# Building the stack's constant rows on another engine, and copying them ahead of the first stacking batch

## The chip, the cores and the metric

One Trainium2 chip, of which the kernel uses one core. The metric is the device time of one execution in microseconds, the median of the runs of a kernel. The engines are named as in the profile: PE (TensorE matmul, with its weight loads as PEld), DVE (VectorE), ACT (ScalarE), POOL (GpSimd) and SP (SyncE, which here only issues DMAs). [...]

## The reference, cut to what matters

A decoder layer over 4 sequences of 256 positions with width 512: causal self-attention with 32 heads of 16, then a cross-attention with 32 query heads over 64 context rows, then a routed feed-forward layer, each followed by a residual and a layer norm. The change lies in the self-attention:

```python
qkv = hidden_states @ qkv_w + qkv_b
q, k, v = jnp.split(qkv, 3, axis=-1)          # 32 heads of 16
q = _rope(q, cos, sin); k = _rope(k, cos, sin)
scores = jnp.einsum('bqhd,bkhd->bhqk', q, k) * scale
scores = scores + (1.0 - causal) * MASK_VAL   # MASK_VAL = -66504
probs = jax.nn.softmax(scores, axis=-1)
ctx = jnp.einsum('bhqk,bkhd->bqhd', probs, v).reshape(b, s, e)
return ctx @ out_w + out_b
```

## The kernel before

Every fp32 product is made from a high and a low part of both operands (high times high, high times low, low times high). Weights and inputs are split so when they arrive: one engine copies the high part, another subtracts it from the raw value.

**Projection stage** (about 39 to 111 us of the span). The 1024 positions are eight tiles t of 128. For each tile PE runs three products of 12 matmuls (queries, keys, values; a run of 36 matmuls in the trace is the last third of tile t and the first two thirds of tile t + 1, with the transposes of the tile before in between). The raw tile comes by `x_load(t)` from SP's queue into one of two buffers, ACT (`x_high`) copies the high part, POOL (`minus`) makes the low part, and only then may PE begin the tile (`x_lo`). DVE adds the bias and rotates (`project`), PE transposes the result (`turn_qk`), ACT (`qk_high`, line 593) and DVE (`qk_low`, line 962) split it into `cpt`, which holds two sequences ("batches" b of two tiles) at a time.

**Stacking.** The attention products read their operands from `stk`, where each head has 53 rows: 16 high, 16 low, 5 constant rows and 16 more. The three groups of 16 rows are copied from `cpt` to `stk` by DMA, 24 DMAs for a batch (`stack_batch`, line 264), all issued by SP. The 5 constant rows carry the causal mask and a place for the softmax shift. POOL builds them once for one corner of `stk` (`const_rows`, lines 412 to 424: a scale of one column, then per half a row of 8x128 values, a memset of 8x128, and twice two rows of 4x128; for two partition ranges, `par` 0 and 1), between its low parts of tiles 2, 3 and 4. SP then copies them to the rest of `stk` with 6 DMAs (line 282), each of 5 partitions.

**What orders the work around the change.** SP's queue is a list in program order: inputs, `x_load(2)` to `x_load(5)`, the 24 DMAs of batch 0 with `x_load(6)` and `x_load(7)` among them, the 6 constant DMAs, the 24 DMAs of batch 1, `wout`, and later batches 2 and 3, which wait for the attention to free their places. `cpt` has two places, so ACT's `qk_high` of tile 4 waits for all of batch 0 to have landed (`d_stk[0]`), and that of tile 6 for all of batch 1 (`d_stk[1]`). Behind `qk_high` of tile 6, ACT has the softmax shifts and the exponentials of the attention, and DVE has `qk_low` of tile 6 ahead of the row maxima (`score_max`, line 979) of the second attention step.

**Attention stage** (about 111 to 280 us): 32 items of 4 heads. PE computes scores of item k (`natural`, line 1445), transposed scores of item k - 2 (`turned`, line 1473), values of item k - 3 (line 1489), with the last transposes of tiles 6 and 7 between the first items. PE waits for all constant rows (`d_crow`) ahead of the first item.

```python
            for t in range(2, 6):
                x_load(t)
            sp.wait_ge(qk_hi, 4)
            sp.wait_ge(qk_lo, 4)
            stack_batch(0, between)
            sp.wait_ge(crow_done, 14)
            const_rows(0)
```

Of the kernel before, what the change touches and what calls it, by code (L numbers as in the profile page):

```python
# [18 lines left out]
ALU = mybir.AluOpType  # L19
ACT = mybir.ActivationFunctionType  # L20
AX = mybir.AxisListType
F32 = mybir.dt.float32
# [3 lines left out]
P = 128  # L26
# [3 lines left out]
H, D = 32, 16  # L30
# [8 lines left out]
MASK_A, MASK_B = -1632.0, 163.0  # L39
# [6 lines left out]
def decoder_layer(nc, xT, x, ctxT, mask, wqkv, qkvb, wout, outb, wqT, wkT, wvT, woT, qn, kn,  # L46
                  gateT, baseT, baseb, loraAT, loraB, rope, ident, causal, order, out):
    with ExitStack() as ctx:
        base_at = 16512

        def at(name, kb, shape, dt):

            return nc.alloc_sbuf_tensor_at(name, shape, dt, offset=base_at + int(kb * KB))

        def sem(name):
            return ctx.enter_context(nc.semaphore(name))
# [7 lines left out]
        identf = at("identf", c0, [P, P], F32)  # L64
# [9 lines left out]
        small = at("small", c0 + 2, [P, 256], F32)  # L74
# [19 lines left out]
        stk = at("stk", 110, [P, 2, 2, 4, 4, SEQ], F32R)  # L94
# [49 lines left out]
        d_const, d_ctx, d_wo, d_f, d_crow, d_bias = map(  # L144
            sem, ("d_const", "d_ctx", "d_wo", "d_f", "d_crow", "d_bias"))
# [8 lines left out]
        consts_ready, dve_consts = sem("consts_ready"), sem("dve_consts")  # L154
        ctx_hi, ctx_lo, kv_hi, kv_lo = map(sem, ("ctx_hi", "ctx_lo", "kv_hi", "kv_lo"))
# [3 lines left out]
        w_hi, w_lo, x_hi, x_lo = map(sem, ("w_hi", "w_lo", "x_hi", "x_lo"))  # L159
        qkv_mm, qkv_free, rope_step, rope_done = map(sem, ("qkv_mm", "qkv_free", "rope_step", "rope_done"))  # L160
        crow_done, qk_tr, qk_hi, qk_lo = map(sem, ("crow_done", "qk_tr", "qk_hi", "qk_lo"))
# [20 lines left out]
        NCONST = 8  # L182
# [26 lines left out]
        def turned_bank(t, a):  # L209

            return 7 if t == NT - 1 else (4 if t == NT - 2 else 6) + a

        def rotated(t):

            return qlast if t == NT - 1 else qrot
# [20 lines left out]
        def _(sp):  # L236
# [17 lines left out]
            def x_load(t):  # L254
                sp.wait_ge(x_lo, t - 1)
                sp.wait_ge(x_hi, t - 1)
                sp.dma_start(xraw[:, t % 2], xT[t]).then_inc(d_x[t % 2], 16)

            def stack_rows(b, par, hp, group):

                rows = slice(D * (2 * hp + par), D * (2 * hp + par + 1))
                row = 64 * par + (0, D, 2 * D + 5)[group]
                pieces = (slice(0, 4, 2), slice(0, 4, 3), slice(1, 3))[group]
                sp.dma_start(stk[row:row + D, 1 - b % 2, :, hp, :, :].bitcast(F32).rearrange("p a c k -> p a (c k)"),  # L264
                             cpt[rows, b % 2, pieces, :, :].bitcast(F32).rearrange("p a c k -> p a (c k)")
                             ).then_inc(d_stk[b], 16)

            def stack_batch(b, third=None):

                for n in range(6):  # L270
                    group = n // 2
                    for hp, par, g in ((n % 2, 0, group), (2 + n % 2, 1, (group + 1) % 3),
                                       (2 + n % 2, 0, (group + 1) % 3), (n % 2, 1, group)):
                        stack_rows(b, par, hp, g)
                    if third and n % 2 == 1:
                        third(n // 2)

            def const_rows(slot):
                for par in range(2):
                    own = slice(64 * par + 2 * D, 64 * par + 2 * D + 5)  # L280
                    for half in range(1 - slot, 2):
                        sp.dma_start(stk[own, slot, :, 2 * half:2 * half + 2].bitcast(F32)
                                     .rearrange("p a h c k -> p a (h c k)"),
                                     stk[own, 0, :, 0:2].bitcast(F32).rearrange("p a h c k -> p a (h c k)")
                                     ).then_inc(d_crow, 16)
# [2 lines left out]
                if n < 2:  # L288
                    x_load(6 + n)

            for t in range(2, 6):
                x_load(t)
            sp.wait_ge(qk_hi, 4)
            sp.wait_ge(qk_lo, 4)
            stack_batch(0, between)
            sp.wait_ge(crow_done, 14)
            const_rows(0)
            sp.wait_ge(w_hi, 3)
            sp.wait_ge(w_lo, 3)
            sp.wait_ge(v_mm, 4)  # L300
            const_rows(1)
            sp.wait_ge(qk_hi, 8)
            sp.wait_ge(qk_lo, 8)
            stack_batch(1)
# [62 lines left out]
        def _(pool):  # L367
            def minus(hi, lo, raw):

                return nc.gpsimd.tensor_tensor(lo, raw, hi.bitcast(F32), ALU.subtract)  # L370
# [18 lines left out]
            def w_low(n):  # L389
                pool.wait_ge(d_w[n], 16)  # L390
                pool.wait_ge(w_hi, n + 1)
                minus(ws[:, 0, n], ws[:, 1, n], wraw[:, n]).then_inc(w_lo, 1)
# [5 lines left out]
                minus(xs[:, s, 0], xs[:, s, 1], xraw[:, s]).then_inc(x_lo, 1)  # L398
            pool.wait_ge(w_lo, 2)
            w_low(2)  # L400
            def const_rows(par):

                own = slice(64 * par + 2 * D, 64 * par + 2 * D + 5)

                def column(n):
                    at_ = 64 * par + 2 * D + n
                    return identf[own, at_:at_ + 1].unsqueeze(1)

                rows = stk[own, 0, :, 0:2]
                edge = small[own, 200:201]  # L410
                queries_ = rows[:, 0].rearrange("p h c k -> p (h c) k")
                nc.gpsimd.tensor_scalar(edge, identf[own, 64 * par + 2 * D + 4:64 * par + 2 * D + 5], MASK_B, None,
                                        ALU.mult).then_inc(crow_done, 1)
                pool.wait_ge(crow_done, 7 * par + 1)
                nc.gpsimd.tensor_scalar(queries_[:, :, 0:P], column(4).broadcast_to([5, 8, P]), MASK_A, None, ALU.mult
                                        ).then_inc(crow_done, 1)
                pool.wait_ge(crow_done, 7 * par + 2)
                nc.gpsimd.memset(queries_[:, :, P:].bitcast(F32), 0.0).then_inc(crow_done, 1)
                for r in range(2):
                    pool.wait_ge(crow_done, 7 * par + 3 + 2 * r)  # L420
                    nc.gpsimd.tensor_scalar(rows[:, 1, r, :, 0:P], column(2 * par + r).broadcast_to([5, 4, P]), -1.0,
                                            None, ALU.mult).then_inc(crow_done, 1)
                    pool.wait_ge(crow_done, 7 * par + 4 + 2 * r)
                    nc.gpsimd.tensor_tensor(rows[:, 1, r, :, P:], edge.unsqueeze(1).broadcast_to([5, 4, P]),
                                            column(2 * par + r).broadcast_to([5, 4, P]), ALU.subtract
                                            ).then_inc(crow_done, 1)
                pool.wait_ge(crow_done, 7 * par + 7)

            pool.wait_ge(d_const, 16 * NCONST)
            pool.wait_ge(kv_hi, 4)  # L430
            pool.wait_ge(kv_lo, 4)
            for t in range(2, NT):
                pool.wait_ge(d_x[t % 2], 16 * (t // 2) + 16)
                pool.wait_ge(x_hi, t + 1)
                minus(xs[:, t % 2, 0], xs[:, t % 2, 1], xraw[:, t % 2]).then_inc(x_lo, 1)
                if t in (2, 3):
                    pool.wait_ge(x_lo, t + 1)
                    const_rows(t - 2)

# [149 lines left out]
        def _(act):  # L591
# [13 lines left out]
            for u in range(4):  # L605
                act.wait_ge(k_tr, u + 1)
                n, t = u // 2, u % 2
# [4 lines left out]
            def qk_high(t, a):  # L612

                if t >= 4 and a == 0:
                    act.wait_ge(d_stk[t // 2 - 2], NSTK)
                act.wait_ge(qk_tr, 2 * t + a + 1)
                copy(compact(t, 2 * a), heads(ps[:, turned_bank(t, a), :], 4)).then_inc(qk_hi, 1)

            def x_high(t):
                act.wait_ge(d_x[t % 2], 16 * (t // 2) + 16)  # L620
                act.wait_ge(qkv_mm, 3 * t - 3)
                copy(xs[:, t % 2, 0], xraw[:, t % 2]).then_inc(x_hi, 1)
# [29 lines left out]


            act.sem_inc(y_init, 2)
            for t in range(NT):
                if 1 <= t < NT - 1:
                    qk_high(t - 1, 0)
                    qk_high(t - 1, 1)
                if t + 2 < NT:
                    x_high(t + 2)  # L660
# [174 lines left out]
        def _(dve):  # L835
            tt = nc.vector.tensor_tensor
# [80 lines left out]
            value_out(3)  # L917
            nc.vector.tensor_copy(causb[:], causf[:]).then_inc(dve_consts, 1)
            nc.vector.tensor_scalar(diagb[:], identf[:], MASK_A, None, ALU.mult).then_inc(dve_consts, 1)


            dve.wait_ge(kv_lo, 4)
# [138 lines left out]
            with dve.Fori(1, NT // 2) as u:  # L1061
                for s in range(2):
                    t = 2 * u + s
# [196 lines left out]
            with dve.Fori(0, NT // 2 - 1) as u:  # L1260
                for s in range(2):
                    t = 2 * u + s
# [74 lines left out]
        def _(pe):  # L1337
# [52 lines left out]
            def turn_qk(t, a):  # L1390

                pe.wait_ge(rope_done, 2 * t + 2)
                for c in range(4):
                    last = turn(ps[:, turned_bank(t, a), c * P:(c + 1) * P], rotated(t)[:, a, c * P:(c + 1) * P])
                last.then_inc(qk_tr, 1)
# [396 lines left out]
```

## Time and profile before

| | us |
|---|---|
| median of 3 runs | 834.59 (832.73 to 837.85) |
| the profiled execution: its time | 834.03 |
| the profiled execution: its span | 832.3 |
| PE busy | 760.8 (91%) |
| DVE busy | 535.7 (64%) |
| ACT busy | 354.7 (43%) |
| POOL busy | 373.3 (45%) |

The span is what the trace shows; the time has 1.7 us around it. A time that is compared with a run is taken from the profiled execution's 834.03. In the page's 40 slices PE is at nine tenths or more nearly everywhere from the third on; the seventh slice (124.8 to 145.6 us) is the one place in the middle where the clock granted to PE falls to 0.6. A "wait" in a row names the engine and line whose end released the waiting instruction.

### The profile page before, as it was taken

What the parts mean: (1) busy time and instruction counts of PE and PEld (TensorE: products, weight loads), DVE (VectorE), ACT (ScalarE), POOL (GpSimd) and SP (SyncE); (2) the same over time, 40 slices, a digit from 0 to 9 for tenths busy, and PEclk for the clock granted to TensorE, in tenths of its full rate; (3) what the DMA queues carried; (4) which work ended last, traced back from release to release, by engine and by line L of the source; (5) the groups of instructions that cost most, each with busy time, mean ns of one, the idle gap of its engine ahead of it and who ended that gap; (6) DMA issues with size and microseconds to landing.
All of it is one profiled execution on the core that took longest, in us unless ns stands there. A gap on an engine that the chain in (4) does not pass through costs nothing.

```text
span 832.3 us, 13268 instructions
## 1 busy us (share of the span) xinstructions
PE 760.8 (91%) x4648; PEld 567.1 (68%) x4648; DVE 535.7 (64%) x874; ACT 354.7 (43%) x672; POOL 373.3 (45%) x344
## 2 busy tenths in 40 slices
PE   5899968999999799989999999999999999967995
PEld 4778844555555477767777777787777877745863
DVE  4899756777776483456656467666574675767435
ACT  2212105777777343345354263643534534443111
POOL 3576101232000544765645746548456564454402
PEclk9999996999999999999999999999999999989898
DMA  8405791082830023120110201101111002000002
GB/s 331 148 14 100 119 161 38 2 139 36 137 135 2 16 61 102 36 67 14 50 38 25 76 13 38 50 25 52 36 38 38 0 0 101 0 0 1 1 1 101
DMA packets 23151, 48.70 MB, mean 59 GB/s; under 512 B 4622, under 2 KB 5390, under 8 KB 22414
## 3 DMA queue, kind: packets, MB, share of 16 engines
q1 hardware_dynamic: 23114, 48.20, 23.3%
q8 instruction: 23, 0.38, 0.2%
q14 instruction: 14, 0.11, 0.0%
HBM read 33.02 MB, written 2.10 MB: 42 GB/s over the span
## 4 chain that ended last, share of the span: by engine, by line
PE 59%; DVE 16%; issue 11%; POOL 7%; ACT 2%; SPq 2%; DMA 2%; POOLq 0%; DVEq 0%; ACTq 0%
PE ps L1344 21%; PE ps L1602 7%; PE ps L1565 5%; PE ps L1348 5%; PE ps L1489 4%; DVE wxs L839 3%; PE ps L1473 3%; PE ps L1445 3%; PE ps L1591 3%; PE ps L1476 2%; PE ps L1448 2%; DVE vwa L1114 2%; SPq L264 2%; DVE vwb L1114 2%; PE ps L1561 2%
## 5 line engine op out<-in xcount | busy, mean ns | idle before, releaser
L1344 PE MATMUL ps<-x1T,wqs 128*128 128x512 f32 x768 | 188.9, 395 | 1.4 <-DVE x1T L1036 1.4
L1344 PEld LDWEIGHTS ps<-x1T,wqs 128*128 128x128 f32 x768 | 143.0, 189 | 31.2 <-DVE x1T L1036 1.6
L704 ACT ACTIVATE sq<-ps 128x512 f32<-128x512 f32 x64 | 38.2, 597 | 129.4 <-PE ps L1344 129.1
L979 DVE TENSOR_REDUCE small<-ps 128x4 f32<-128x1024 f32 x64 | 78.2, 1224 | 12.1 <-PE ps L1448 10.2
L635 ACT ACTIVATE pt<-ps 128x512 f32<-128x512 f32 x128 | 69.5, 595 | 32.0 <-PE ps L1476 31.2
L499 POOL TENSOR_TENSOR prob<-prob,maskx 128x512 f32<-128x512 f32 x32 | 42.0, 1313 | 60.4 <-DVE prob L1088 60.4
L1344 PE MATMUL ps<-ws,xs 128*128 128x512 f32 x288 | 67.6, 392 | 1.6 <-POOL ws L370 0.8
L1565 PEld LDWEIGHTS ps<-KTx,qT 128*128 128x128 f32 x512 | 59.9, 192 | 13.2 <-issue 13.2
L453 POOL COPY vst<-vx 128x128 f32<-128x128 f32 x32 | 9.4, 296 | 129.4 <-PE ps L1489 127.2
L1565 PE MATMUL ps<-KTx,qT 128*128 (+1 forms) x512 | 64.3, 279 | 0.0
L1344 PEld LDWEIGHTS ps<-ws,xs 128*128 128x128 f32 x288 | 53.5, 188 | 13.1 <-POOL ws L370 1.2
L493 POOL TENSOR_TENSOR small<-small,mhalf 128x8 f32<-128x8 f32 x32 | 52.6, 1645 | 17.6 <-DVE small L1082 17.5
L1602 PE MATMUL ps<-vwb,pT 128*128 128x512 f32 x192 | 52.6, 427 | 8.0 <-DVE yacc L1120 7.8
L1120 DVE TENSOR_TENSOR yacc<-ps,yacc 128x512 f32<-128x512 f32 x64 | 43.1, 685 | 25.1 <-PE ps L1602 24.9
L1114 DVE TENSOR_TENSOR vwb<-ps,vwb 64x512 fp32r<-64x512 f32 x64 | 44.1, 689 | 19.6 <-ACT vwb L593 18.6
L509 POOL TENSOR_TENSOR prob<-prob,small 128x512 f32<-128x512 f32 x32 | 33.5, 1045 | 51.3 <-DVE small L1101 51.3
L1591 PE MATMUL ps<-wxs,vsp 128*128 128x512 f32 x192 | 53.4, 412 | 1.9 <-DVE vwa L1114 1.6
L1114 DVE TENSOR_TENSOR vwa<-ps,vwa 64x512 fp32r<-64x512 f32 x64 | 44.0, 688 | 13.9 <-ACT vwa L593 13.0
L1602 PEld LDWEIGHTS ps<-vwb,pT 128*128 128x128 f32 x192 | 38.3, 206 | 19.9 <-issue 12.0
L1602 PE MATMUL ps<-vwa,pT 128*128 128x512 f32 x192 | 50.4, 399 | 1.3 <-DVE yacc L1120 1.3
L370 POOL TENSOR_TENSOR wqs<-wqraw,wqs 128x512 fp32r<-128x512 f32 x32 | 41.1, 1288 | 23.0 <-DVE wqs L839 23.0
L593 ACT ACTIVATE vwb<-ps 64x512 fp32r<-64x512 f32 x64 | 38.0, 594 | 26.5 <-PE ps L1591 25.5
(171 smaller groups left out, 1414.7 us busy)
## 6 DMA issues: line engine op xcount, KB each, us to landing
stk<-cpt SPq DMA_DIRECT2D x96, 128.0 KB, 5.2
wqraw<-in_wqT SPq DMA_DIRECT2D x32, 256.0 KB, 2.6
wxraw<-in_woT SPq DMA_DIRECT2D x32, 256.0 KB, 2.6
wraw<-in_wqkv SPq DMA_DIRECT2D x3, 1024.0 KB, 11.5
kvraw<-in_wkT SPq DMA_DIRECT2D x2, 1024.0 KB, 6.9
kvraw<-in_wvT SPq DMA_DIRECT2D x2, 1024.0 KB, 10.9
xraw<-in_xT SPq DMA_DIRECT2D x8, 256.0 KB, 4.3
xres<-in_x SPq DMA_DIRECT2D x8, 256.0 KB, 2.6
```

The source lines that it names most:

```text
L370: return nc.gpsimd.tensor_tensor(lo, raw, hi.bitcast(F32), ALU.subtract)
L493: nc.gpsimd.tensor_tensor(small[:, 80:88], small[:, 72:80], mhalf[:], ALU.pow).then_inc(n_r, 1)
L499: nc.gpsimd.tensor_tensor(p.rearrange("p (b c) k -> p b c k", b=B), p.rearrange("p (b c) k -> p b c k", b=B), m, ALU.add).then_inc(p_maske ...
L635: nc.scalar.activation(pt[:, i % 2, u // 2, u % 2, :, :], heads(ps[:, 4 + u % 2, :], 2), ACT.Exp, scale=0.25).then_inc(s_exp, 1)
L979: nc.vector.tensor_reduce(heads(top_of(i, c), 2), ps[:, 2 * c:2 * c + 2, :].rearrange("p r (j k) -> p r j k", j=2), AX.X, ALU.max).then_in ...
L1114: last = tt(vws(2 * pair + d)[own, 1, head // 2, :], ps[XS * d:XS * (d + 1), 5 + n % 2, :], vws(2 * pair + d)[own, 0, head // 2, :].bitcas ...
L1120: tt(yacc[:, 2 * b + c], ps[:, y_bank(c), :], yacc[:, 2 * b + c], ALU.add).then_inc(y_add, 1)
L1344: last = mm(dst, left(a, k), right(b, k), start=at_ == 0, stop=at_ == len(n) - 1)
L1348: return nc.tensor.transpose(dst, src, identf[:])
L1565: last = mm(ps[:, 2, t * XS:(t + 1) * XS], qT[:, j % 2, t * P:(t + 1) * P], KTx[:, g, t // 2 * XS:(t // 2 + 1) * XS], start=True, stop=True)
L1591: last = mm(ps[:, 5 + n % 2, :], vsp[:, a, n // 4 * P:(n // 4 + 1) * P], wxs[:, n % 4, w, :], start=i == 0, stop=i == 2)
L1602: last = mm(ps[:, y_bank(c), :], pT[:, a, p, 2 * b + c, :], vws(b)[:, w, p, :], start=i == 0, stop=i == 5)
```

## The change

The constant rows are built by ACT, and their copies come ahead of batch 0 in SP's queue.

- POOL loses `const_rows` (14 instructions) and its wait for the constants.
- DVE gains four tiny instructions ahead of its first `project`: for both partition ranges the scaled column and the two differences that POOL made before, counted on `dve_consts`.
- ACT gains `const_rows(0)` ahead of `x_high(2)` and `const_rows(1)` ahead of `qk_high` of tile 0, six activations each, after a wait for `dve_consts` of 7.
- SP issues the 6 constant DMAs after `x_load(3)` and ahead of `x_load(4)` and `x_load(5)`. It waits there for `crow_done` of 6 (counted by ACT, three for each half).

```diff
@@ SP
-            for t in range(2, 6):
+            for t in range(2, 4):
                 x_load(t)
-            sp.wait_ge(qk_hi, 4)
-            sp.wait_ge(qk_lo, 4)
-            stack_batch(0, between)
-            sp.wait_ge(crow_done, 14)
+            sp.wait_ge(crow_done, 6)
             const_rows(0)
             sp.wait_ge(w_hi, 3)
             sp.wait_ge(w_lo, 3)
             sp.wait_ge(v_mm, 4)
             const_rows(1)
+            for t in range(4, 6):
+                x_load(t)
+            sp.wait_ge(qk_hi, 4)
+            sp.wait_ge(qk_lo, 4)
+            stack_batch(0, between)
             sp.wait_ge(qk_hi, 8)
             sp.wait_ge(qk_lo, 8)
             stack_batch(1)
@@ ACT
+            def const_rows(par):
+                own, first = const_of(par)
+                rows = stk[own, 0, :, 0:2]
+                queries_ = rows[:, 0].rearrange("p h c k -> p (h c) k")
+
+                def column(ap, n):
+                    return ap.unsqueeze(1).broadcast_to([5, n, P])
+
+                mask_row = identf[own, first + 4:first + 5]
+                nc.scalar.activation(queries_[:, :, 0:P], column(mask_row, 8), ACT.Copy, scale=MASK_A)
+                nc.scalar.activation(queries_[:, :, P:], column(mask_row, 8), ACT.Copy, scale=0.0
+                                     ).then_inc(crow_done, 1)
+                for r in range(2):
+                    head = first + 2 * par + r
+                    nc.scalar.activation(rows[:, 1, r, :, 0:P], column(identf[own, head:head + 1], 4), ACT.Copy,
+                                         scale=-1.0)
+                    nc.scalar.activation(rows[:, 1, r, :, P:], column(small[own, 202 + r:203 + r], 4), ACT.Copy
+                                         ).then_inc(crow_done, 1)
+            act.wait_ge(kv_hi, 4)
+            act.wait_ge(kv_lo, 4)
+            act.wait_ge(dve_consts, 7)
             for t in range(NT):
+                if t <= 1:
+                    const_rows(t)
                 if 1 <= t < NT - 1:
                     qk_high(t - 1, 0)
@@ DVE
+            for par in range(2):
+                own, first = const_of(par)
+                nc.vector.tensor_scalar(small[own, 200:201], identf[own, first + 4:first + 5], MASK_B, None, ALU.mult
+                                        ).then_inc(dve_consts, 1)
+                dve.wait_ge(dve_consts, 4 + 2 * par)
+                last = tt(small[own, 202:204], small[own, 200:201].broadcast_to([5, 2]),
+                          identf[own, first + 2 * par:first + 2 * par + 2], ALU.subtract)
+                last.then_inc(dve_consts, 1)
@@ POOL, in the loop over t
                 minus(xs[:, t % 2, 0], xs[:, t % 2, 1], xraw[:, t % 2]).then_inc(x_lo, 1)
-                if t in (2, 3):
-                    pool.wait_ge(x_lo, t + 1)
-                    const_rows(t - 2)
```

SP's queue from the third input tile to the first DMA of batch 1, in the kernel before (`stk<-stk` are the constant rows, `stk<-cpt` the stacking):

```order
L257 DMA xraw<-in_xT 128x512 [waits x_hi,x_lo] x4
L264 DMA stk<-cpt 16x2x1024 [waits qk_lo,qk_hi]
L264 DMA stk<-cpt 16x2x1024 x7
L257 DMA xraw<-in_xT 128x512 [waits x_hi,x_lo]
L264 DMA stk<-cpt 16x2x1024 x8
L257 DMA xraw<-in_xT 128x512 [waits x_hi,x_lo]
L264 DMA stk<-cpt 16x2x1024 x8
L282 DMA stk<-stk 5x2x2048 [waits crow_done]
L282 DMA stk<-stk 5x2x2048
L282 DMA stk<-stk 5x2x2048 [waits v_mm,w_lo,w_hi]
L282 DMA stk<-stk 5x2x2048 x3
L264 DMA stk<-cpt 16x2x1024 [waits qk_lo,qk_hi]
```

The same stretch of SP's queue in the changed kernel, up to the last input tile:

```order
L262 DMA xraw<-in_xT 128x512 [waits x_hi,x_lo] x2
L287 DMA stk<-stk 5x2x2048 [waits crow_done]
L287 DMA stk<-stk 5x2x2048
L287 DMA stk<-stk 5x2x2048 [waits v_mm,w_lo,w_hi]
L287 DMA stk<-stk 5x2x2048 x3
L262 DMA xraw<-in_xT 128x512 [waits x_hi,x_lo] x2
L269 DMA stk<-cpt 16x2x1024 [waits qk_lo,qk_hi]
L269 DMA stk<-cpt 16x2x1024 x7
L262 DMA xraw<-in_xT 128x512 [waits x_hi,x_lo]
L269 DMA stk<-cpt 16x2x1024 x8
L262 DMA xraw<-in_xT 128x512 [waits x_hi,x_lo]
```

The 6 constant DMAs left the place between batch 0 and batch 1 and stand between the fourth and the fifth input tile; batch 1 now follows batch 0 at once.

ACT's instructions after the key projections, in the kernel before (`xs` is the high part of an input tile, `cpt` that of a rotated tile):

```order
L608 ACTIVATE KTx<-ps,wqk 128x4x128 [waits k_tr] x3
L593 ACTIVATE xs<-xraw 128x512 [waits qkv_mm,d_x0]
L593 ACTIVATE cpt<-ps 128x4x128 [waits qk_tr] x2
L593 ACTIVATE xs<-xraw 128x512 [waits qkv_mm,d_x1]
L593 ACTIVATE cpt<-ps 128x4x128 [waits qk_tr] x2
```

The same place in the changed kernel:

```order
L581 ACTIVATE KTx<-ps,wqk 128x4x128 [waits k_tr] x3
L638 ACTIVATE stk<-identf 5x8x128 [waits dve_consts,kv_lo,kv_hi]
L639 ACTIVATE stk<-identf 5x8x128
L643 ACTIVATE stk<-identf 5x4x128
L645 ACTIVATE stk<-small 5x4x128
L643 ACTIVATE stk<-identf 5x4x128
L645 ACTIVATE stk<-small 5x4x128
L566 ACTIVATE xs<-xraw 128x512 [waits qkv_mm,d_x0]
```

Six activations stand ahead of the high part of input tile 2; six more of the same shapes follow it, ahead of the first `cpt` pair.

## Rows read from the trace of the kernel before

**Rows 1.** Waits, 111.5 to 145 us: waiting line, releaser, us in total, times, longest.
```profile
ACT cpt L593 <- DMA stk<-cpt: 23.9, 1, 23.9
PE ps L1445 <- DVE small L979: 10.4, 1, 10.4
```
**Rows 2.** Chain that ended last, 40 to 145 us: start us, us, what.
```profile
55.38 8.21 PE ps L1344 x36
...
73.52 8.21 PE ps L1344 x36
...
118.72 6.68 DMA stk<-cpt
...
125.42 0.61 ACT cpt L593
...
127.34 1.14 DVE small L979
...
128.53 0.80 PE ps L1445 x4
...
139.61 0.43 PE ps L1445 x4
```
**Rows 3.** Timeline of SP's queue, 28 to 130 us: start us, us from first to last issue.
```profile
71.19 5.59 SPq L264 DMA_DIRECT2D stk<-cpt  x8
...
90.25 9.30 SPq L282 DMA_DIRECT2D stk<-stk  x6
99.66 19.70 SPq L264 DMA_DIRECT2D stk<-cpt  x24
```
**Rows 4.** DMA issues of the span: count, KB each, median us to landing.
```profile
stk<-cpt SPq DMA_DIRECT2D x96, 128.0 KB, 5.2
...
xraw<-in_xT SPq DMA_DIRECT2D x8, 256.0 KB, 4.3
...
stk<-stk SPq DMA_DIRECT2D x6, 80.0 KB
```
**Rows 5.** Stretches: us, then PE, PEld, DVE, ACT, POOL busy, PE clock, DMA share, GB/s.
```profile
73.00:95.00 22.00, 22.00 (x109) 18.36 (x108) 19.42 (x28) 3.44 (x6) 4.70 (x4) 1.00 1.03 164
95.00:105.00 10.00, 10.00 (x50) 8.34 (x49) 8.00 (x14) 2.69 (x5) 1.29 (x1) 1.00 0.43 71
105.00:119.00 14.00, 11.68 (x68) 8.25 (x66) 9.64 (x14) 0.00 (x0) 1.06 (x3) 1.00 1.01 165
```
**Rows 6.** Stretches around PE's wait, and one of the later attention.
```profile
111.50:118.20 6.70, 5.18 (x39) 3.06 (x38) 5.00 (x7) 0.00 (x0) 1.06 (x3) 1.00 1.05 162
118.20:128.50 10.30, 0.00 (x0) 0.00 (x0) 2.45 (x4) 2.85 (x5) 0.00 (x0) 0.70 0.87 181
128.50:139.50 11.00, 10.97 (x60) 5.67 (x60) 5.92 (x6) 6.18 (x11) 0.00 (x0) 0.51 0.01 1
...
180.00:200.00 20.00, 20.00 (x197) 11.34 (x194) 14.63 (x22) 14.49 (x27) 6.67 (x15) 1.00 0.48 72
```
**Rows 7.** ACT's groups by shape, whole span: busy us, mean ns, idle before.
```profile
L593 ACT ACTIVATE stk<-ps 4x512 fp32r<-4x512 f32 x64 | 37.5, 587 | 10.0 <-PE ps L1348 9.2
...
L593 ACT ACTIVATE xs<-xraw 128x512 fp32r<-128x512 f32 x6 | 3.8, 634 | 18.4 <-PE ps L1344 18.4
...
L593 ACT ACTIVATE bases<-baseraw 128x2048 fp32r<-128x2048 f32 x1 | 1.9, 1912 | 0.0
```
**Rows 8.** Timeline of POOL, 45 to 110 us: start us, us; first and last of the fourteen.
```profile
51.35 0.55 POOL L412 TENSOR_SCALAR small<-identf 5x1 f32<-5x1 f32 x1
...
72.45 1.04 POOL L424 TENSOR_TENSOR stk<-small,identf 5x512 fp32r<-5x512 f32 x1
73.57 1.30 POOL L370 TENSOR_TENSOR xs<-xraw,xs 128x512 fp32r<-128x512 f32 x1
```
**Rows 9.** Timeline of DVE, 44 to 60 us.
```profile
46.12 1.28 DVE L929 TENSOR_TENSOR qraw<-ps,qkvbs 128x512 f32<-128x512 f32 x2
```
**Rows 10.** Line 910, the nearest tiny instruction of DVE: min/median/max ns.
```profile
L910 DVE TENSOR_SCALAR wqk<-wqn,wkn x1: 198/198/198, 36.4 to 36.4; 128x1 f32<-128x1 f32 x1
```
**Rows 11.** Timeline of ACT, 40 to 130 us: idle before, and releaser, in brackets.
```profile
97.26 1.09 ACT L593 ACTIVATE cpt<-ps 128x512 fp32r<-128x512 f32 x2 [11.16 <-DMA stk<-cpt]
```
**Rows 12.** Timeline of PE, 96 to 118 us.
```profile
99.71 1.04 PE L1348 MATMUL ps<-identf,qrot 128*128 128x128 f32 x8
...
114.32 1.09 PE L1348 MATMUL ps<-identf,qrot 128*128 128x128 f32 x8 [1.14 <-DVE vx L955]
```

More of the change, by code:

```diff
@@ L211, in turned_bank, with const_of @@
             return 7 if t == NT - 1 else (4 if t == NT - 2 else 6) + a
+        def const_of(par):
+            first = 64 * par + 2 * D
+            return slice(first, first + 5), first
         def rotated(t):
@@ L400, in _ @@
             w_low(2)
[L401 to L431, printed above, removed]
             for t in range(2, NT):
```

## The prediction

> **What bounds the kernel now.** I read the chain of work first, then the waits where it leaves PE, then SP's queue, then the stretches. Up to 111 us the chain is PE itself: runs of 36 matmuls follow one another [rows 2], and PE is busy for the whole of 73 to 95 us [rows 5]. Then it leaves PE. SP's DMAs of batch 1 are the chain up to the last one, issued at 118.72 and landed at 125.40; ACT's `qk_high` of tile 6 starts at 125.42, DVE's `qk_low` and `score_max` follow, and PE goes on at 128.53 [rows 2]. The waits say the same: ACT stood 23.9 us for batch 1, and PE 10.4 us for the row maximum behind it [rows 1]. That is the one long wait of PE in the attention, and a second cost hangs on it. From 111.5 to 118.2 PE's clock was 1.00; over the idle 10.3 us the mean is 0.70, and for the 11.0 us after it 0.51, PE being busy all along [rows 6]. So the clock fell from its full level (2.4 GHz) to half (1.2 GHz) while PE stood, and eleven microseconds of work ran at half before it rose.
>
> Why batch 1 is late is in SP's queue: batch 0 is issued from 71.19, the six constant DMAs take SP from 90.25 to 99.55, and only then does batch 1 begin, at 99.66 [rows 3]. The DMA engines are full at a share of 1.03 and 164 GB/s from 73 to 95 us and at 165 GB/s from 105 to 119, but move 71 GB/s at a share of 0.43 in the hole between, where the constant rows are carried [rows 5].
>
> **The change part by part.**
>
> POOL loses fourteen instructions between 51.35 and 73.49 [rows 8]. None ends a wait of PE: the low part of tile 4 directly behind them ends at 74.87, and PE wants tile 4 at 73.52 + 8.21 x 12/36 = 76.26 [rows 2, 8]. Worth nothing by itself.
>
> DVE's four tiny instructions go ahead of its step at 46.12 [rows 9]. The nearest row has 0.198 us [rows 10], so 0.8 us, from nothing (hidden) to 0.8 (on the path). I take nothing: PE transposes tile 0 only just ahead of the run at 55.38, and DVE's eight half-tile steps from 46.12 at 0.65 us each end two microseconds or more before that.
>
> ACT's twelve activations. No row has 5 partitions with a broadcast source; 4x512 takes 0.587, 128x512 from SBUF 0.634, 128x2048 1.912 [rows 7]. A line through the last two gives 1.06 us for 1024 elements. One half is 2 x 1.06 + 4 x 0.61 = 4.6 us. The other end is POOL's pace, 22.14 us from 51.35 to 73.49 with one low part of 1.3 in it, about 10 us a half. I take ACT's rows, since the engine sets the pace there and not the partitions (4 and 128 partitions differ by 8%). Start 46.9, first half to 51.5, high part of tile 2 to 52.1, second half to 56.7. Tile 2 is then ready on POOL at about 53.6; PE wants it at 55.38 + 2.74 = 58.1 [rows 2]. Hidden.
>
> SP now waits for `crow_done` from `x_load(3)` until 56.7. Queued behind that wait: the six constant DMAs, `x_load(4)`, `x_load(5)`, batch 0. Six issues took 9.3 us behind a full queue [rows 3] and would take 4.2 at the pace of batch 0 (5.59 us for 8). I take the slow end: 66.0. `x_load(4)` then lands 4.3 us later [rows 4], 70.3; with ACT's 0.63, POOL's 1.30 and hand-offs of 0.2 tile 4 is ready at 72.5, 3.8 us before PE wants it. SP is free at 67.3, before batch 0's start at 71.19. Both hidden; the cover is 3.8 us.
>
> A rule speaks against this place. The Trainium skill, "DMA: Bandwidth & Descriptors" (Why a DMA increments its semaphore by 16 and not by 1), says that a DMA spreads over the largest number of engines up to 16 that divides its slowest dimension: 5 for these copies, always the lowest-numbered. The trace's share of 0.43 in the hole [rows 5], which has the tail of batch 0 and the head of batch 1 in it too, is near 5 of 16. By the rule each of five engines carries 96 KB of constant rows, an estimated 9.6 us at the 164 GB/s of 16 engines, however fast SP issues; the pieces of `x_load(4)` on those five wait behind them, tile 4 is ready at about 72, and the time is the same 821.7. What the rule takes away is the quick end of 4.2 us.
>
> The gain. Batch 1 follows batch 0 at 90.25 instead of 99.66. Its landing comes out two ways. With its own duration, 125.42 - 99.66 = 25.76, it lands at 116.0. By bytes: batch 0 has landed when ACT is let go at 97.26 [rows 11]; 24 x 128 KB = 3.15 MB [rows 4] at 165 GB/s are 19.1 us, so 116.4. I take 116.2. Bounds: ACT cannot begin before PE has turned half of tile 6, about 114.9 [rows 12]; and the 1 MB of `wout`, whose issue is now free at the end of the projections, could share the engines with the end of batch 1, 119. So ACT moves by 9.2 us, and `score_max` and PE behind it: 128.53 becomes 119.3, and PE's idle time falls from 10.3 to 1.1 us.
>
> The clock. PE was idle for 1.5 of the 6.7 us before the long wait, at a clock of 1.00 [rows 6], so 1.1 us should leave it there. The 11.08 us from 128.53 to 139.61 [rows 2] were all PE at 0.51. At full level PE alone needs 5.7, but ACT has 6.18 of its own in that stretch [rows 6], and the first items hand over from PE's transposed scores to ACT's exponentials and back twice, about 0.9 each. I take 8.0, a saving of 3.1; bounds 0 (the clock falls all the same) and 4.8 (ACT's 6.2 alone).
>
> After that nothing is tied to the clock on the wall: batches 2 and 3 wait for attention items, PE is busy for 20.00 of the 20 us in which batch 2 is on its way [rows 6], and all later loads wait for progress. So the shift reaches the end.
>
> Sum: 9.2 + 3.1 = 12.3 us; 834.03 - 12.3 = 821.7. The profiled execution lies 0.6 below the median of the runs shown, 834.59, within their scatter.
>
> **The rivals.**
>
> *The clock falls in the short wait too.* For it: the stage from 111.5 is patchy. Against: the 1.00 of that stretch. Gain 9.2: 824.8.
>
> *Batch 1's DMAs hold up batch 0's tail.* Now 24 full-width DMAs, not constant rows, follow batch 0. ACT's `qk_high` of tile 4 waits for batch 0 until 97.26 [rows 11], and PE's transposes at 99.71 [rows 12] come just after DVE's low part of it, so a late batch 0 costs PE nearly one for one. If its last 7 us were shared out evenly, PE loses some 6.5 and goes to half clock for a while: about 829. Against: batch 0's last DMAs landed within 7.1 us of their issue with other DMAs behind them too. The Trainium skill, "DMA: Bandwidth & Descriptors" (Queues, rings and completion order), says that each DMA engine takes the descriptors of one queue in order; by that rule batch 0 is not held up and the time is the forecast's 821.7. No row here shows the order inside an engine.
>
> *The wait stays in good part.* If what spaced batch 1 is SP's issue (19.7 us for 24 [rows 3]) slowed further by a full queue, only half the 9.4 us comes through and the clock still falls: about 829.5.
>
> *Tile 4 comes late.* If ACT works at POOL's pace, its halves end at 66.7, `x_load(4)` leaves at 76.0 and tile 4 is ready at 82.4: PE stands 6.2 us, at half clock for a while after (3 to 4). Of 12.3 some 2.5 remain: 831.5.
>
> *Slower than before.* The same place, further: SP's wait and the six copies hold `x_load(4)`. Each microsecond after the cover of 3.8 costs one, with about 4 for the clock on top. It decides where the stand is 8.3 us, that is where the tile lands later than 82.4. If the five-partition copies took three times their 9.3 us, it lands at 88.9, PE stands 14.9: 834 - 12.3 + 14.9 + 4 = 841. For it: only that their speed on an idle queue is unseen. Against: the hole of rows 5 carried them in under 10 us.
>
> **How the numbers follow.** Forecast 0.68; clock falls 0.09; batch 0 held up 0.07; wait stays 0.06; tile 4 late 0.06; slower 0.04. The forecast's own bounds: 819 (landing 114.9, saving 4.8) and 825 (landing 119, saving 2.5). Forecast and fallen clock hold 0.77; to 828, which takes in a part of the two rivals near 829 and the runs' scatter, it is 8 in 10: 819 to 828. One per cent, 8.3 us, is about what a measurement can tell here. Faster by more: forecast and fallen clock, 0.77. Within: 0.19. Slower: 0.04.
>
> **What would show it.** ACT's twelve activations near 0.6 and 1.06 us, ending by 57; the six constant DMAs issued from about 57 and done by 67; tile 4 ready ahead of 76.3, no wait of PE on POOL between 55 and 111; SP's batch 1 beginning at about 90; ACT let go at 114.9 to 119 instead of 125.42; PE's wait on `score_max` 1 to 2 us; a clock of 1.00 from 111 to 140. A wait of PE for the low part of tile 4 or 5, for `qk_low` of tile 4 near 99.7, or a clock near 0.5 after 119 would make the prediction wrong.

## The result, and the profile after

The changed kernel takes 825.07 us (median of four runs; 823.54 to 827.06) against 834.24 for the kernel before: a ratio of 0.9885, 95% interval 0.9847 to 0.9924. A ratio here and below is not the quotient of the two medians: it is worked out from the single runs, without two in a slower state that the medians hold (845.16 of the order alone, 837.81 of the changed kernel again). Its profiled execution took 824.95 (span 823.2), so the two profiles differ by 9.08 us. The forecast was 821.7, with 819 to 828 around it.

The long wait is gone, as the waits of the changed kernel from 111.5 to 145 us show (us in total, times, longest; line 566 is before's 593, 1451 its 1445, 985 its 979):

```profile
ACT cpt L566 <- DMA stk<-cpt: 15.3, 1, 15.3
...
PE ps L1451 <- DVE small L985: 1.8, 1, 1.8
```

ACT still waits for batch 1, but 8.6 us less than in [rows 1], and PE's wait for the row maximum fell from 10.4 us to 1.8.

The queue of SP in the changed kernel (start us, us from first to last issue):

```profile
55.80 9.35 SPq L287 DMA_DIRECT2D stk<-stk  x6
65.26 3.50 SPq L262 DMA_DIRECT2D xraw<-in_xT  x2
70.26 6.15 SPq L269 DMA_DIRECT2D stk<-cpt  x8
...
83.18 22.05 SPq L269 DMA_DIRECT2D stk<-cpt  x32
111.56 0.39 SPq L314 DMA_DIRECT2D woraw<-in_wout  x1
```

The six copies take SP as long as in [rows 3], now at a time when PE waits for nothing behind them. The last 32 stacking DMAs are one run: 8 of batch 0 and 24 of batch 1, with no hole between. The stretches (columns as in [rows 5]) show the same on the DMA engines, and beside it the one thing that went otherwise than forecast:

```profile
73.00:95.00 22.00, 22.00 (x108) 18.43 (x107) 17.48 (x29) 3.44 (x6) 3.27 (x3) 1.00 1.03 165
95.00:105.00 10.00, 10.00 (x49) 8.34 (x48) 8.00 (x14) 2.69 (x5) 1.29 (x1) 1.00 1.05 154
...
118.20:128.50 10.30, 8.44 (x42) 4.66 (x42) 7.29 (x8) 5.88 (x11) 0.00 (x0) 0.61 0.00 1
128.50:139.50 11.00, 11.00 (x104) 5.76 (x106) 6.76 (x11) 7.39 (x14) 2.66 (x6) 0.90 0.01 1
```

From 95 to 105 the engines now move 154 GB/s, where [rows 5] had 71. But PE's clock is 0.61 over 118.2 to 128.5 and rises only after that. The chain that ended last (start us, us, what) has the landing and the first items:

```profile
104.63 12.03 DMA stk<-cpt
...
116.69 0.61 ACT cpt L566
...
118.61 2.27 DVE small L985 x2
...
120.92 0.59 PE ps L1354 x2
...
130.91 0.43 PE ps L1451 x4
```

Batch 1 landed at 116.67, for 125.40 in [rows 2]. Item 3's second scores, the last row, stand at 130.91 for 139.61: the kernel is 8.70 us ahead there, of the 9.08 at its end. Two transposes take 0.59 us at 120.92, where the same two for the item before took 0.38 at 116.44, and four score matmuls take 0.43 at 130.91: the half and the full level of the clock (as 0.80 and 0.43 in [rows 2]). Item 2's first scores at 119.79 still ran at full; from there to 130.9 PE ran at half, as before. The 8.7 us are still there at the end of the attention: its last value matmul starts at 270.4 us for 279.1.

### The profile page after: what moved, and what is told of

The parts are those of the page before. It is cut to its first block, busy times and chain, and to the rows that moved or that the text cites. A ratio compares the mean times of both kernels' runs of the same rounds, so it can differ in the third digit from the quotient of the medians.

```text
span 823.2 us, 13270 instructions
## 1 busy us (share of the span) xinstructions
PE 760.2 (92%) x4648; PEld 566.2 (69%) x4648; DVE 534.0 (65%) x878; ACT 363.2 (44%) x684; POOL 355.2 (43%) x330
## 4 chain that ended last, share of the span: by engine, by line
PE 57%; DVE 16%; issue 11%; POOL 7%; SPq 4%; DMA 2%; ACT 2%; DVEq 0%; POOLq 0%; ACTq 0%
PE ps L1350 18%; PE ps L1608 7%; PE ps L1571 5%; PE ps L1354 5%; PE ps L1495 4%; SPq L269 4%; DVE wxs L837 3%; PE ps L1479 3%; PE ps L1451 3%; PE ps L1597 3%; PE ps L1482 2%; PE ps L1454 2%; DVE vwa L1120 2%; DVE vwb L1120 2%; PE ps L1567 2%
## 5 line engine op out<-in xcount | busy, mean ns | idle before, releaser
L466 POOL TENSOR_TENSOR small<-small,mhalf 128x8 f32<-128x8 f32 x32 | 52.6, 1643 | 17.3 <-DVE small L1088 17.1
L1608 PE MATMUL ps<-vwb,pT 128*128 128x512 f32 x192 | 48.4, 399 | 8.1 <-DVE yacc L1126 7.9
L1608 PEld LDWEIGHTS ps<-vwb,pT 128*128 128x128 f32 x192 | 34.3, 188 | 19.7 <-issue 13.5
## 6 DMA issues: line engine op xcount, KB each, us to landing
wraw<-in_wqkv SPq DMA_DIRECT2D x3, 1024.0 KB, 11.6
```

The lines of the kernel that those rows point to most:

```text
L466: nc.gpsimd.tensor_tensor(small[:, 80:88], small[:, 72:80], mhalf[:], ALU.pow).then_inc(n_r, 1)
L1608: last = mm(ps[:, y_bank(c), :], pT[:, a, p, 2 * b + c, :], vws(b)[:, w, p, :], start=i == 0, stop=i == 5)
```

## The experiments

Each is compared with runs of the kernel before on the same chip.

**ACT builds the rows, the copies stay where they were.**

```diff
@@ SP, changed kernel
-            for t in range(2, 4):
+            for t in range(2, 6):
                 x_load(t)
+            sp.wait_ge(qk_hi, 4)
+            sp.wait_ge(qk_lo, 4)
+            stack_batch(0, between)
             sp.wait_ge(crow_done, 6)
             const_rows(0)
...
             const_rows(1)
-            for t in range(4, 6): ...
-            stack_batch(0, between)
             sp.wait_ge(qk_hi, 8)
```

> The changed kernel with SP's queue put back in its old order: ACT builds the constant rows early, but their six copies stay between batch 0 and batch 1. Theory (the place of the copies in SP's queue is the whole gain): batch 1 begins at 99 to 100 us and lands near 125, PE waits about 10 us for the row maximum, time as before, within 2 us of 834. Rival (part of the gain is that POOL and DVE are freed during the projections): 829 to 831.

Measured: 834.39 against 834.05, ratio 1.0006 (0.9977 to 1.0034). Its queue and its waits of PE:

```profile
89.26 9.16 SPq L287 DMA_DIRECT2D stk<-stk  x6
98.52 19.94 SPq L269 DMA_DIRECT2D stk<-cpt  x24
```

```profile
PE ps L1449 <- DVE small L983: 9.9, 1, 9.9
```

Building the rows on ACT, with POOL freed of them, is worth nothing by itself that these runs can tell. The gain needs the place of the copies.

**The order alone.** POOL builds, and the copies come ahead of batch 0 all the same.

```diff
@@ SP, kernel before
             for t in range(2, 6):
                 x_load(t)
+            sp.wait_ge(crow_done, 14)
+            const_rows(0)
...
+            const_rows(1)
             sp.wait_ge(qk_hi, 4)
             sp.wait_ge(qk_lo, 4)
             stack_batch(0, between)
-            sp.wait_ge(crow_done, 14)
-            const_rows(0)
...
-            const_rows(1)
```

> The kernel before with only the order of SP's queue changed: POOL still builds the constant rows (until about 73.5 us), and the six copies come behind the sixth input tile and ahead of batch 0. Theory (the new place pays only because ACT has the rows ready by 56 us): SP is held until about 83, batch 0 starts there and lands near 109, so that PE waits about 10 us at the transposes of tile 5 near 100; batch 1 lands near 128; time 836 to 841. Rival (the order alone is the gain): 825 to 829.

Measured: 838.09 against 832.49, ratio 1.0048 (1.0010 to 1.0087). SP was held until 83, batch 0 let ACT go at 109.92, and PE waited in two places for what came late with it:

```profile
73.36 9.68 SPq L282 DMA_DIRECT2D stk<-stk  x6
```

```profile
PE ps L1348 <- DVE cpt L962: 7.0, 1, 7.0
PE ps L1344 <- POOL xs L370: 3.3, 1, 3.3
```

The first is the transposes of tile 5, as expected, though at 111.9 us and not near 100. The second came before it and was not expected: it is the low part of tile 6, at 97.6 us, since that tile's load stands among the DMAs of batch 0 and left at 90.69. So neither half of the change pays without the other: with the rows ready by 56 us the early place pays, with the rows ready at 73 it does not, and the early rows need the early place.

**The copies on ACT's queue.** What was it about the copies that held batch 1 up, SP's 9.3 us of issuing or the DMA engines that carry them?

```diff
@@ changed kernel: SP issues no copies; ACT, behind the high part of tile 6
+                if t == 4:
+                    act.wait_ge(crow_done, 6)
...
+                    const_copies(0)
+                    const_copies(1)
```

> The changed kernel with the six copies issued by ACT on its own DMA queue, at its stand behind the high part of tile 6 (about 86 us), so that SP is not held and batch 1 follows batch 0 at once. Theory A (what delayed batch 1 was SP, held 9.3 us while it issued the six copies): batch 1 lands at 116 to 118 as in the changed kernel, time near 825. Theory B (the few DMA engines that carry the copies are what delays batch 1, whoever issues them): these engines carry 96 KB more each in the same stretch, some 9 us; batch 1 lands at 123 to 126 although its first DMA leaves at about 90, batch 0 lands later than 97 too, and the time is 832 or more.

Measured: 836.64 in one run (before 834.05). SP's run of 32 stacking DMAs began at 83.47 with no copy in it, but took 34.01 us for the 22.05 of the changed kernel (SP, then ACT; start us, us, idle before in brackets):

```profile
83.47 34.01 SPq L269 DMA_DIRECT2D stk<-cpt  x32
```

```profile
85.90 10.88 ACTq L635 DMA_DIRECT2D stk<-stk  x6
106.73 1.09 ACT L549 ACTIVATE cpt<-ps 128x512 fp32r<-128x512 f32 x2 [20.36 <-DMA stk<-cpt]
...
129.24 1.09 ACT L549 ACTIVATE cpt<-ps 128x512 fp32r<-128x512 f32 x2 [17.93 <-DMA stk<-cpt]
```

Batch 0 lands near 106.7, 9.5 us later than the 97.26 of [rows 11], and batch 1 at 129.2. At this place in time the copies cost their 9 us whoever issues them; freeing SP of them does not bring batch 1 forward. That the DMA engines are where the time goes is read from this one run: SP's pace fell although it issued no copy. By the rule in the Trainium skill, "DMA: Bandwidth & Descriptors" (Why a DMA increments its semaphore by 16 and not by 1), a DMA of five partitions runs on five engines. These runs agree: 480 KB cost as much time as 9 us of the stacking at 164 GB/s, three times their bytes.

**The copies done twice** in the new place, for the price of the forecast's slower case.

```diff
@@ SP, changed kernel (PE waits for twelve)
             const_rows(1)
+            sp.wait_ge(d_crow, 6 * 16)
+            const_rows(0)
+            const_rows(1)
             for t in range(4, 6):
```

> The changed kernel with the six constant copies done twice in their new place, the second six after the first have landed. It puts a price on the forecast's slower case. The changed kernel had tile 4 ready at 73.1 us, 3.0 us before PE took it. Theory (behind that cover every microsecond counts, and batch 0 is held up as well): the second set ends near 76.5, tile 4 is ready near 83 and PE waits 6 to 7 us for it, batch 0 begins near 80 instead of 70.3, batch 1 lands near 126, time 833 to 837. Rival (a pile of small copies does not hold up the wide input load): tile 4 ready by 78, time below 829.

Measured: 838.9 in one run (before 832.49).

```profile
56.00 23.29 SPq L287 DMA_DIRECT2D stk<-stk  x12
```

```profile
86.68 1.26 POOL L380 TENSOR_TENSOR xs<-xraw,xs 128x512 fp32r<-128x512 f32 x1 [26.00 <-ACT xs L569]
```

```profile
PE ps L1353 <- POOL xs L380: 11.6, 1, 11.6
```

The mechanism holds, the size was low: the second set could start only when the first had landed, some 4.6 us after its issue, so `x_load(4)` was 14.1 us later than in the changed kernel instead of 10. Tile 4 was ready at 87.94, 14.8 us later than the 73.10 of the changed kernel, and PE waited 11.6 of them: the cover, which the changed kernel has left there, is about 3 us.

**Filling PE's wait in the kernel before,** to measure the clock's share alone.

```diff
@@ PE, kernel before
+            def fill(n):
+                for _ in range(n):
+                    mm(heads(ps[64:, 6, SEQ:], 2), causb[:, 64:], diagb[:].unsqueeze(1).broadcast_to([P, 2, P]),
+                       start=True, stop=True)
...
                 if k == 0:
+                    pe.wait_ge(qk_lo, 2 * NT - 4)
+                    fill(12)
                     pe.wait_ge(qkv_free, 3 * NT + 6)
...
                 elif k == 1:
                     turn_qk(NT - 1, 0)
+                    fill(88)
```

> The kernel before with 100 extra small matmuls on PE in its two waits (12 before the transposes of tile 6, 88 in the wait of 10.4 us for the row maximum), into a part of PSUM that nothing reads. Nothing else moves: batch 1 still lands near 125. It measures the clock's share by itself. Theory: clock 1.00 throughout, the first items after the wait take 8 us instead of 11, time 3 us below before, about 831. Rival (the exponentials, not PE, set the pace there): 834, within 1 us.

Measured: 831.62 against 834.05, ratio 0.9959 (0.9925 to 0.9993). The stretches and two score groups of PE:

```profile
118.20:128.50 10.30, 10.30 (x95) 9.98 (x95) 1.90 (x3) 2.46 (x5) 0.00 (x0) 1.00 0.94 195
128.50:139.50 11.00, 9.66 (x87) 5.63 (x85) 8.27 (x11) 7.29 (x14) 1.33 (x3) 1.00 0.00 1
```

```profile
129.12 0.50 PE L1445 MATMUL ps<-stk 53*128 53x256 f32 x4
...
137.18 0.50 PE L1445 MATMUL ps<-stk 53*128 53x256 f32 x4
```

With the clock at 1.00 throughout, the stretch from item 2's first scores to item 3's second takes 8.06 us instead of 11.08 [rows 2]. The clock is worth 3.0 us here, where the forecast had 3.1. The medians differ by 2.4. The profiled execution itself took 834.26, no less than before's 834.03: the clock was lower elsewhere, 0.83 over 270 to 290 us and 0.90 over 40 to 60, where the kernel before had 1.00 in both.

**Filling the short gaps of the changed kernel,** with 27 and with 45 such matmuls (12, 3 and 3, 18 and 9; the 54 in its expectation is a wrong sum).

```diff
@@ PE, changed kernel, the one with 45
+                if k in (1, 2):
+                    fill(3)
                 if 1 <= k <= NI:
                     turn_max(k - 1)
...
                 if k < NI:
                     natural(k, 1)
+                if k == 2:
+                    fill(9)
                 if k == 0:
+                    pe.wait_ge(qk_lo, 2 * NT - 4)
+                    fill(12)
...
                     turn_qk(NT - 1, 0)
+                    fill(18)
```

The one with 27 has only `fill(12)` and, in place of `fill(18)`, `fill(15)`.

> The changed kernel with 27 extra small matmuls on PE (12 in its wait of 1.1 us before the transposes of tile 6, 15 in the wait of 1.8 us before item 2), into a part of PSUM that nothing reads. Theory (the gaps of PE between 111 and 120 us make the clock fall, and the forecast's 3.1 us for the stretch after it were right in size): clock 1.00 from 111 to 140, item 3's second scores at about 127.5 to 128.5 instead of 130.8, time 822 to 823. Rival (the clock falls for another reason than idle PE): clock 0.5 from 120 to 130 as in the changed kernel, time 825 to 826.

> The changed kernel with 54 small extra matmuls instead of the 27 of the run before it (12 before the transposes of tile 6; 3 before each of the first two turns of row maxima; 18 before item 2; 9 between item 2's second scores and item 0's second transposed scores), into a part of PSUM that nothing reads. With 27 the clock fell at 124.2 us behind an idle 0.9 us, instead of at 120.4. Theory (what makes the clock fall is the idle share of PE in this stage, and the 0.9 us were still too much): clock 1.00 from 111 to 140, item 3's second scores 2 to 3 us earlier than the 130.8 of the changed kernel, time 822 to 823. Rival (the clock falls here whatever fills the gaps, because small matmuls of 64 columns do not count as work): clock 0.5 for some 7 to 10 us again, time 825 or more.

Measured: with 27, 825.13 against 834.05, ratio 0.9880 (0.9834 to 0.9925), no better than the changed kernel. The clock fell behind the next gap, at 124.3, PE's transposed scores already being slow (0.80 us, for 0.50 at 121.80):

```profile
124.27 0.80 PE L1479 MATMUL ps<-stk 53*128 53x256 f32 x4 [0.88 <-ACT pt L608]
```

With 45, 824.3 against 832.49, ratio 0.9900 (0.9862 to 0.9938), and in the profile a clock of 1.00:

```profile
118.20:128.50 10.30, 10.30 (x86) 7.11 (x84) 6.94 (x8) 6.91 (x13) 0.00 (x0) 1.00 0.11 40
```

So small matmuls can hold the clock here: 45 of them, which leave PE no wait from 111.5 to 128.5, did so in this profile, and 27 did not. From the first scores to item 3's second this profile needs 17.1 us (112.80 to 129.90) where the changed kernel needs 19.45 (111.46 to 130.91), 2.35 less; the projections in front of it ended 1.3 later, which no run here explains. The medians of so few runs do not tell 45 from none.

**The load of `wout` held back.** In the changed kernel this 1 MB leaves at 111.56, while batch 1 is still on its way.

```diff
@@ SP, changed kernel
             sp.wait_ge(qkv_mm, 3 * NT)
+            sp.wait_ge(d_stk[1], NSTK)
             sp.dma_start(woraw[:], wout...
```

> The changed kernel with the load of the output weights (1 MB) held back until batch 1 has landed. In the changed kernel it left at 111.6 us, and batch 1 landed at 116.7, half a microsecond after the forecast. Theory (the load shares the DMA engines with the end of batch 1): batch 1 lands at 115 to 115.8, time 0.5 to 1.5 us lower, near 824. Rival (each DMA engine takes the queue in order, so the load cannot hold up what stands before it): batch 1 lands at 116.5 to 117, time as the changed kernel.

Measured: 823.5 against 832.49, ratio 0.9896 (0.9831 to 0.9961). The profile, ACT and then PE:

```profile
115.36 1.08 ACT L567 ACTIVATE cpt<-ps 128x512 fp32r<-128x512 f32 x2 [13.86 <-DMA stk<-cpt]
```

```profile
118.92 0.50 PE L1452 MATMUL ps<-stk 53*128 53x256 f32 x4 [0.75 <-DVE small L986]
...
127.03 0.50 PE L1452 MATMUL ps<-stk 53*128 53x256 f32 x4
```

Batch 1 lands 1.3 us earlier, PE waits 0.75 us, its clock stays at 1.00, and item 3's second scores stand at 127.03: 12.6 us ahead of [rows 2]. That is the forecast's whole sum, in a kernel with one wait more. The whole execution, 822.28, is 11.75 below the profiled one of the kernel before.

**The three beside one another,** since those runs lay far apart: the changed kernel again, the later load, and the later load with 36 fill matmuls (9 instead of 18 ahead of item 2; its expectation says 45).

> The changed kernel itself once more, beside the two others on the same chip, for their comparison, and to see whether its clock falls behind item 1 in another profile too. Theory (a wait of PE of 1.8 us in this stage makes it fall): batch 1 lands at 116 to 118, clock about 0.5 from 120 to 130 us again, time 824 to 826. Rival (the fall in the first profile was chance): clock 1.00 from 111 to 140, time 821 to 823.

> The changed kernel with the load of the output weights held back until batch 1 has landed, in more rounds beside the changed kernel itself, since the first four runs lay between 818.7 and 830.7. Theory (batch 1 lands at 115.4 instead of 116.7, PE waits 0.8 instead of 1.8 us and its clock mostly stays at 1.00): 1 to 3 us below the changed kernel. Rival (the first profile was a lucky one, and the clock falls as often as in the changed kernel): 0 to 1 us below it.

> The changed kernel with the load of the output weights held back until batch 1 has landed and with 45 small extra matmuls in PE's gaps (9 instead of 18 before item 2, since that wait is shorter here), into a part of PSUM that nothing reads. Theory (the two add: batch 1 lands 1.3 us earlier, and the clock stays at 1.00 in every run): 821 to 822.5, and 1 to 3 us below the kernel with the later load alone in its slower runs. Rival (the extra matmuls cost PE what the clock gives back): as the later load alone or up to 1 us above.

Measured, with 832.88 for the kernel before:

| | median us | ratio to before (95%) | mean clock of the runs |
|---|---|---|---|
| changed kernel again | 825.64 | 0.9903 (0.9867 to 0.9938) | 0.953 to 0.975 |
| `wout` later | 821.66 | 0.9870 (0.9823 to 0.9918) | 0.965 to 0.981 |
| `wout` later, 36 extra | 822.58 | 0.9867 (0.9822 to 0.9911) | 0.973 to 0.981 |

In the changed kernel's profile of this series, an execution of 832.46 and so not a typical one, batch 1 landed at 118.35, PE waited 2.5 us and its clock was down from 121.4 to about 141; with the later load the clock stayed up (first the changed kernel's wait and stretch, then the later load's stretch):

```profile
PE ps L1451 <- DVE small L985: 2.5, 1, 2.5
```

```profile
128.50:139.50 11.00, 11.00 (x68) 5.35 (x70) 5.24 (x7) 5.42 (x11) 1.33 (x3) 0.50 0.01 1
```

```profile
118.20:128.50 10.30, 8.12 (x72) 4.59 (x73) 7.60 (x9) 6.70 (x13) 1.06 (x3) 1.00 0.22 86
```

Holding the load back is 4.0 us below the changed kernel by the medians; the two intervals against before still overlap. In all three profiles with the later load the time from PE's first scores to batch 1's landing is 3.75 to 4.7 us, in the four with the load in its place 5.2 to 6.0. So the load behind batch 1 on the same queue does delay it, against the rival of the first run with the later load. The extra matmuls add nothing to that; the rival for them (they cost what the clock gives) is the nearer one, though 0.9 us between the medians is not told apart.

## Why the prediction was right, and what it missed

**POOL, DVE, ACT: right.** ACT's first and last constant activations are

```profile
46.94 1.06 ACT L638 ACTIVATE stk<-identf 5x1024 fp32r<-5x1024 f32 x1 [7.61 <-DVE small L923]
...
55.17 0.61 ACT L645 ACTIVATE stk<-small 5x512 fp32r<-5x512 f32 x1
```

1.06 and 0.61 us as taken; they end at 55.78, a microsecond early, because back-to-back activations overlap a little (the second starts 0.97 us after the first). The DVE instructions cost PE nothing: PE's second run of 36 matmuls starts at 55.27, for 55.38 in [rows 2]. With POOL freed, and nothing else moved, no time changes (the first experiment).

**SP and the cover of tile 4: right, a little less than said.** The copies took the slow end, 9.35 us. ACT's high part and POOL's low part of tile 4:

```profile
71.03 0.63 ACT L566 ACTIVATE xs<-xraw 128x512 fp32r<-128x512 f32 x1 [6.02 <-DMA xraw<-in_xT]
```

```profile
71.81 1.29 POOL L377 TENSOR_TENSOR xs<-xraw,xs 128x512 fp32r<-128x512 f32 x1 [11.33 <-ACT xs L566]
```

Ready at 73.1 for a forecast 72.5; PE did not wait. The cover is about 3 us, not 3.8.

**Batch 1's landing: right, in part by luck.** 116.67 for 116.2, so the 9.2 us became 8.7. Batch 1 began 1.4 us earlier than assumed (88.80 for 90.25) and took 27.9 us from its first issue to its landing, 2.1 more than the 25.76 taken over from before. About 1.3 of these belong to `wout`, which the forecast kept as a bound and not as a term: held back, it lets batch 1 land at 115.36.

**The clock: wrong in the changed kernel, right in size.** The step that failed is that PE's clock would stay at 1.00 through a short wait, because it had done so through 1.5 idle microseconds before. Those were spread over several gaps, the longest 1.14 us [rows 12], and the same gaps stand ahead of the wait in the changed kernel (PE busy for 5.05 of the 6.70 us from 111.5, at 1.00). PE then waited 1.8 us on top of them, instead of 1.1, and the clock fell: the first rival, written at 824.8, and measured 824.95. By the prediction's own last sign, a clock near 0.5 after 119, its account was wrong there. The time lies within 819 to 828 because that range took in this rival, to which it gave a chance of 0.09 beside 0.68 for its forecast. The term itself was well sized: filling the wait of the kernel before gave 3.0 us for the 3.1, and the kernel with the later load, where the wait was 0.75, stood 12.6 us ahead at item 3 for the 12.3 forecast.

**The other rivals.** Batch 0 was not held up by the DMAs of batch 1 behind it on the same queue: ACT was let go at 96.98 for 97.26 [rows 11]. By the copies on a second queue, ACT's, it was, by 9.5 us, and batch 1 was delayed by the `wout` behind it on its own queue, by about 1.3. The wait did not stay, tile 4 did not come late, and PE would begin to lose time only with the copies some 3 us longer.

**Open.** What decides between a clock that stays and one that falls in this stage. It fell behind waits of 1.8 and 2.5 us in the changed kernel's two profiles and behind 0.9 us with 27 extra matmuls. It stayed at 1.00 in two profiles with the later load, through waits of 0.75 and 0.9 us and of 0.9 and 0.9, and in the filled kernel before through 0.9. No single gap separates these, nor does the idle time of the stage: from 111.5 to 124.2 us PE was idle for 1.7 us with 27 extra matmuls, where the clock fell, and for 3.4 and 3.5 with the later load, where it stayed. So it is not shown that the later load kept the clock up by shortening the wait.

## What to carry to other kernels

A DMA queue that is full is a resource like an engine: look for stretches in which its GB/s fall although work is waiting, and move narrow copies (few partitions, few DMA engines) from there to a time when the queue is empty, provided their source can be ready by then. Before counting a clock that a removed wait would give back, look at what idle time is left in that stage: here 1.8 us of a wait that were left carried two to three more behind them. And when a landing becomes the critical moment, see what is issued just behind it on the same queue.

## What was not expected of the hardware

- Six five-partition copies of 80 KB take SP 9.35 us even when they find the queue empty: the first two, at 55.80 and 56.87, take 1.01 and 0.76 us, the next four 1.5 to 2.1 each. 16-partition copies of 128 KB take 0.7 on a full queue.
- A 1 MB load issued some 6.5 us behind the last stacking DMA of the same queue delays that DMA's landing by about 1.3 us (ACT let go at 116.69 against 115.36, and the intervals of the other profiles above).
- Once fallen, the clock stayed at half for ten microseconds although PE was busy nearly all along: in the changed kernel from 120.4 to 130.9 (0.51, PE busy 10.23 of 10.50 us), in the kernel before over the 11.0 us of [rows 6].
